# Ordering the steps of an eight-layer transformer kernel by an absolute timetable

## What was changed

The timetable is now given for each step of each of the eight layers, as differences from one event to the next. `order()` no longer chooses: it sorts all steps by their planned time, and only works out starts, banks and fillers. The limit of open units and both penalties are gone. The assumed cost of a tile change depends on the tile that is left (three values in place of one). Where TensorE was busy less than 0.7 of the last 3.4 us of the plan, a gap longer than 0.33 us (before: 0.75) is given fillers. The steps, their instructions and the emitting code are as before.

```diff
-SWITCH = 0.1
+SWITCH = (0.17, 0.09, 0.105)
-UNITS, SOON, TURN, RELOAD = 2, 0.15, 2.0, 6.0
 LEAST, MARGIN, FILLER, MOST = 0.75, 0.4, 0.225, 8
+LATELY, THIN, LEAST_THIN, MARGIN_THIN = 3.4, 0.7, 0.33, 0.1
...
-LAYER_START = (93.43, 161.02, 153.72, 527.89, 502.08, 575.15, 566.57, 604.82)
 TIMES = {
...
     for name, steps in TIMES.items():
-        seen = {}
-        for a, e in joined[name]:
-            n = seen.setdefault((a % 2, e), len(seen))
-            for step, row in enumerate(steps):
-                times[a, e, step] = LAYER_START[a] + row[n]
+        for step, row in enumerate(steps):
+            having = [(a, e) for a, e in joined[name] if step < len(PLANS[a].steps(e))]
+            times |= {(a, e, step): at for (a, e), at in zip(having, itertools.accumulate(row))}
...
-    def first_of(engine):
...
-                if e[0] in "AB":
-                    units = sorted({unit[n]: released[n] for n in range(BANKS) if unit[n] and unit[n][1][0] == e[0]}.values())
-                    if len(units) >= UNITS:
-                        start = max(start, units[len(units) - UNITS])
...
-                key = meant[x]
-                if engine == "PE" and PLANS[a].tiling(e) != tiling:
-                    key += TURN
-                if PLANS[a].table_of(e, step) not in (None, table):
-                    key += RELOAD
...
+    def busy_of_late(now):
+        since = now - LATELY
+        return sum(max(0.0, end - max(begin, since)) for begin, end in lately) / LATELY
+
+    for x in sorted(meant, key=meant.get):
+        a, e, step = x
+        plan = PLANS[a]
+        engine, us, after = plan.steps(e)[step]
...
-            if gap > LEAST and idle:
-                fill[a, e] = min(idle, key=lambda b: released[b]), min(int((gap - MARGIN) / FILLER), MOST)
+            least, margin = (LEAST_THIN, MARGIN_THIN) if busy_of_late(start) < THIN else (LEAST, MARGIN)
+            if gap > least and idle:
+                count = min(int((gap - margin) / FILLER), MOST)
+                fill[a, e] = min(idle, key=lambda b: released[b]), count
+                lately.append((start - margin - count * FILLER, start - margin))
...
-        if engine == "PE" and PLANS[a].tiling(e) != tiling:
-            tiling = PLANS[a].tiling(e)
-            us += SWITCH
+        if engine == "PE" and plan.tiling(e) != tiling:
+            us += SWITCH[tiling]
+            tiling = plan.tiling(e)
```

More of the change, by code:

```diff
@@ L15 @@
 from contextlib import ExitStack
+import collections
+import itertools
 import numpy as np
@@ L68 @@
 I32 = mybir.dt.int32
-LAYER_START = (93.43, 161.02, 153.72, 527.89, 502.08, 575.15, 566.57, 604.82)
 TIMES = {
[104 rows of a table removed]
[L178 to L181, removed]
-    "Uatt_b": ((89.11,), (-50.07,), (113.91,)),
-    "Ub": ((-214.81,), (-111.07,), (-115.9,)),
-    "Uw": ((122.98, 7.46), (87.78, -36.12), (42.82, 30.69)),
-    "Ud": ((-78.84,), (-89.78,), (-57.09,)),
-    "Ug": ((219.51, -1.91), (220.93, 196.36), (187.11, 51.16)),
-    "Us": ((341.96, 518.07, 645.97),),
-    "Ut": ((302.6, 248.88, 216.79, 126.04),),
-    "Uc": ((156.38,), (196.26,), (233.62,), (180.87,)),
-    "Ux": ((-482.7, -143.66), (-470.6, -169.44), (-465.72, -151.15), (-384.64, -145), (-409.32, -105.32)),
-    "Up": ((-50.07, -95.88, -69.76, -142.67, -322.56, -329.09),),
-    "Fg": ((-201, -173.83, -160.95, -105.34),),
-    "x": ((598.12, 887.59),),
-    "Fw": ((-199.21, -243.47),),
-    "Fq": ((421.73, 437.83),),
-    "k": ((-100.06,),),
-    "Fs": ((-10.44, 270.84),),
-    "Fx": ((562.62,),),
-    "X": ((178.15, 105.38, 797.15, 781.29),),
[220 rows of a table added]
+    "Uqkv": ((1618,), (1714,), (1884,)),
+    "Uvalues": ((720,), (1100,)),
+    "Ubq": ((2015,),),
+    "Ukpre": ((3625,),),
+    "Uatt_b": ((2625,), (2945,), (3775,)),
[17 rows of a table added]
 }
@@ L617, in order @@
 def order():
-    joined = joined_streams()
-    meant = timetable(joined)
+    meant = timetable(joined_streams())
     free = dict(FREE)
-    done, left, follows, known, rank = {}, {}, {}, {}, {}
-    for what, us in LANDED.items():
-        done[0, ("D", *what), 0] = us
-    for events in joined.values():
-        for n, (a, e) in enumerate(events):
-            for step in range(len(PLANS[a].steps(e))):
-                x = a, e, step
-                rank[x] = len(rank)
-                wanted = [y for y in PLANS[a].needs(e, step) if y[1][0] != "D"]
-                landed = [done[y] for y in PLANS[a].needs(e, step) if y[1][0] == "D"]
-                known[x] = wanted + [(a, e, step - 1)] * (step > 0), max(landed, default=0.0)
-                earlier = [events[m] + (step,) for m in range(n) if step < len(PLANS[events[m][0]].steps(events[m][1]))]
-                before = known[x][0] + earlier[-1:]
-                left[x] = len(before)
-                for y in before:
-                    follows.setdefault(y, []).append(x)
@@ L642, in order @@
-    ready = {engine: {} for engine in free}
-    for x, n in left.items():
-        if n == 0:
-            ready[PLANS[x[0]].steps(x[1])[x[2]][0]][x] = known[x][1]
-    holder, unit = [None] * BANKS, [None] * BANKS
+    done = {(0, ("D", *what), 0): us for what, us in LANDED.items()}
+    holder = [None] * BANKS
     banks, fill = {}, {}
     program = {engine: [] for engine in free}
+    lately = collections.deque(maxlen=64)
     tiling, table = 0, TABLES["Z"]
     never = 1e18
-    def first_of(engine):
-        best, starts = None, {}
-        for x, at in ready[engine].items():
-            a, e, step = x
-            wants = PLANS[a].table_of(e, step)
-            start = max(at, free[engine] + (TABLE_LOAD if wants not in (None, table) else 0.0))
-            width = PLANS[a].banks_of(e) if step == 0 else 0
-            if width:
-                start = max(start, min(max(released[n:n + width]) for n in range(BANKS + 1 - width)))
-                if e[0] in "AB":
-                    units = sorted({unit[n]: released[n] for n in range(BANKS) if unit[n] and unit[n][1][0] == e[0]}.values())
-                    if len(units) >= UNITS:
-                        start = max(start, units[len(units) - UNITS])
-            starts[x] = start
-        soonest = min(starts.values(), default=never)
-        for x, start in starts.items():
-            if start <= soonest + SOON and start < never:
-                a, e, step = x
-                key = meant[x]
-                if engine == "PE" and PLANS[a].tiling(e) != tiling:
-                    key += TURN
-                if PLANS[a].table_of(e, step) not in (None, table):
-                    key += RELOAD
-                if best is None or (key, rank[x]) < best[0]:
-                    best = (key, rank[x]), x, start
-        return soonest, best
@@ L681, in order @@
-    nexts = {}
-    changed = set(free)
-    for _ in range(len(rank)):
-        released = [0.0 if h is None else done.get(h, never) for h in holder]
-        for engine in sorted(changed | {"PE"}):
-            nexts[engine] = first_of(engine)
-        engine = min(free, key=lambda engine: nexts[engine][0])
-        _, x, start = nexts[engine][1]
-        a, e, step = x
-        _, us, after = PLANS[a].steps(e)[step]
-        width = PLANS[a].banks_of(e) if step == 0 else 0
+    def busy_of_late(now):
+        since = now - LATELY
+        return sum(max(0.0, end - max(begin, since)) for begin, end in lately) / LATELY
@@ new lines, in order @@
+    for x in sorted(meant, key=meant.get):
+        a, e, step = x
+        plan = PLANS[a]
+        engine, us, after = plan.steps(e)[step]
+        wanted = plan.needs(e, step) + [(a, e, step - 1)] * (step > 0)
+        new_table = plan.table_of(e, step)
+        start = max([free[engine] + (TABLE_LOAD if new_table not in (None, table) else 0.0)] + [done[y] for y in wanted])
+        width = plan.banks_of(e) if step == 0 else 0
+        released = [0.0 if h is None else done.get(h, never) for h in holder]
+        if width:
+            begins = [max([start] + released[n:n + width]) for n in range(BANKS + 1 - width)]
+            start = min(begins)
+            fits = [n for n, begin in enumerate(begins) if begin <= start]
+            beside = {n: sum(0 <= m < BANKS and released[m] <= start for m in (n - 1, n + width)) for n in fits}
+            first = min(fits, key=lambda n: beside[n])
+            banks[a, e] = tuple(range(first, first + width))
@@ L694, in order @@
             idle = [b for b in range(BANKS) if holder[b] is not None and released[b] <= free["PE"]]
-            if gap > LEAST and idle:
-                fill[a, e] = min(idle, key=lambda b: released[b]), min(int((gap - MARGIN) / FILLER), MOST)
-        if width:
-            fits = [n for n in range(BANKS + 1 - width) if max(released[n:n + width]) <= start]
-            beside = {n: sum(0 <= m < BANKS and released[m] <= start for m in (n - 1, n + width)) for n in fits}
-            first = min(fits, key=lambda n: beside[n])
-            banks[a, e] = tuple(range(first, first + width))
```

(24 more changed lines are left out.)

## The program it belongs to

```python
x = x + attn_a(layernorm(x))   # 16 heads of 16, causal softmax over 1024 keys, then @ Wp + bp
x = x + ffn(layernorm(x))      # (silu(x @ wg.T) * (x @ wu.T)) @ wd.T, hidden 768
x = x + attn_b(layernorm(x))   # 16 heads, each query sees a window of 64 keys
x = x + ffn(layernorm(x))

# attn_a
w = einsum('bhqd,bhkd->bhqk', q, k) / dk
w = softmax(w * mask - (1.0 - mask) * NEG_BIG, axis=-1)
a = einsum('bhqk,bhkd->bhqd', w, v)
```

## Baseline

| | before |
|---|---|
| time, median of 3 runs | 1202.73 us (1200.51 to 1209.0) |
| the profiled execution | 1202.65 us, span 1200.9 us |
| mean granted TensorE clock | 0.985 |
| TensorE matmul busy | 1096.6 us (91%), 13309 matmuls |
| TensorE weight load busy | 668.1 us (56%) |
| VectorE busy | 810.4 us (67%) |
| ScalarE busy | 739.7 us (62%) |
| GpSimd busy | 381.3 us (32%) |
| chain of waits that ended last, by engine | PE 65%, DVE 16%, ACT 7%, issue 5% |

### Its profile

One profiled execution on the slowest core, in us unless ns is written; L12 is line 12 of the kernel. 1 busy time (PEld: TensorE's weight loads), 2 busy tenths in 40 slices (PEclk: granted clock), 3 DMA queues, 4 the chain that ended last, 5 costly groups with the idle time before them and its releaser, 6 DMA issues.

```text
span 1200.9 us, 32268 instructions
## 1 busy us (share of the span) xinstructions
PE 1096.6 (91%) x13309; PEld 668.1 (56%) x13309; DVE 810.4 (67%) x1546; ACT 739.7 (62%) x1060; POOL 381.3 (32%) x385
## 2 busy tenths in 40 slices
PE   7878898999998889999999889999899898999997
PEld 5433247766773326766775234776686332477666
DVE  6798826756878853666797792675588778166552
ACT  5366783665556785476555778466646577746653
POOL 7632142123234314202324413222223332421242
PEclk9899999999999999999999999999999899999999
DMA  8610001041132000122223000103023100011201
GB/s 300 213 61 16 7 11 52 32 132 61 51 108 65 16 7 26 60 65 83 81 73 108 21 8 11 52 31 131 28 70 100 49 17 11 7 51 50 63 20 37
DMA packets 70385, 71.64 MB, mean 60 GB/s; under 512 B 26016, under 2 KB 62304, under 8 KB 69344
## 3 DMA queue, kind: packets, MB, share of 16 engines
q1 hardware_dynamic: 70240, 69.56, 17.6%
HBM read 23.60 MB, written 8.39 MB: 27 GB/s over the span
## 4 chain that ended last, share of the span: by engine, by line
PE 65%; DVE 16%; ACT 7%; issue 5%; DMA 3%; POOL 3%; SPq 0%; POOLq 0%; ACTq 0%; DVEq 0%
PE ring L1715 11%; PE ring L1747 8%; PE ring L1748 7%; PE ring L1682 6%; DVE peak L1269 5%; PE ring L1637 5%; ACT probs_causal L1470 4%; PE ring L1761 4%; PE ring L1766 3%; DVE peak_c L1269 3%; PE ring L1587 3%; DVE xn L1162 2%; PE ring L1589 2%; PE ring L1588 2%; PE ring L1607 2%
## 5 line engine op out<-in xcount | busy, mean ns | idle before, releaser
L1470 ACT ACTIVATE probs_causal<-ring 128x1024 f32<-128x1024 f32 (+1 forms) x320 | 286.2, 941 | 130.8 <-PE ring L1682 76.8
L1269 DVE TENSOR_REDUCE peak<-ring 128x2 f32<-128x1024 f32 (+5 forms) x320 | 323.3, 1031 | 55.8 <-PE ring L1637 32.9
L1682 PE MATMUL ring<-q_st,k_st 64*64 64x192 f16 (+5 forms) x2752 | 168.1, 296 | 29.6 <-ACT probs_causal L1470 17.4
L1137 POOL TENSOR_TENSOR h_lo<-h_f,h_hi 128x512 fp32r<-128x512 f32 x96 | 122.1, 1289 | 181.8 <-ACT h_hi L1504 181.5
L1715 PE MATMUL ring<-probs_causal,V 128*32 128x512 f32 (+3 forms) x1536 | 165.8, 513 | 6.1 <-POOL probs_causal L1122 4.6
L1747 PE MATMUL ring<-xf_hi,w_gu_sb 128*128 128x512 f32 x384 | 159.3, 415 | 4.4 <-DVE xf_lo L1169 3.1
L1128 POOL TENSOR_TENSOR onf<-osb,onf 128x512 f32<-128x512 f32 x64 | 81.7, 1277 | 237.4 <-DVE onf L1312 236.9
L1122 POOL TENSOR_SCALAR_AFFINE_SELECT probs_causal<-probs_causal 128x512 f32<-128x512 f32 x128 | 80.7, 634 | 226.2 <-ACT probs_causal L1470 225.8
L1748 PE MATMUL ring<-xf_lo,w_gu_sb 128*128 128x512 f32 x384 | 151.6, 395 | 0.0
L1682 PEld LDWEIGHTS ring<-q_st,k_st 64*64 64x64 f16 x2752 | 67.5, 106 | 144.6 <-ACT probs_causal L1470 68.8
L1637 PE MATMUL ring<-k_st,q_st 64*64 64x512 f16 (+7 forms) x1536 | 123.8, 340 | 25.3 <-DVE peak L1269 16.3
(11 more groups left out here) (157 smaller groups left out, 1974.3 us busy)
## 6 DMA issues: line engine op xcount, KB each, us to landing
q_st<-q_part SPq DMA_DIRECT2D x96, 128.0 KB
w_qkv<-img_qkv SPq DMA_DIRECT2D x7, 1536.0 KB, 7.6
on_lo<-onf SPq DMA_DIRECT2D x64, 128.0 KB, 2.6
k_st<-k_part SPq DMA_DIRECT2D x48, 144.0 KB, 2.1
k_st<-k_part SPq DMA_DIRECT2D x48, 128.0 KB, 2.1
y<-X SPq DMA_DIRECT2D x8, 512.0 KB, 3.0
wp_sb<-img_wp SPq DMA_DIRECT2D x7, 512.0 KB, 3.6
x_next<-in_x SPq DMA_DIRECT2D x3, 1024.0 KB, 5.4
```

The source lines that it names most:

```text
L1137: pool.tensor_tensor(h_lo[m][:], h_f[m][:], h_hi[m][:].bitcast(F32), ALU.subtract).then_inc(h_lo_done, 1)
L1269: dve.tensor_reduce(dst, scores, AX.X, ALU.max).then_inc(a_max, 1)
L1470: act.activation(in_banks(block[0:rows, n % slots], unit, w), heads_of(flat_of(a, e), unit, w)[0:rows], ACT.Exp, scale=back[a % 2]).then_i ...
L1682: last = pe.matmul(psum[BLOCK * m:BLOCK * m + BLOCK, r, per * n:per * n + w], keys[rows_of(r), head, first_key + BLOCK * m:first_key + BLO ...
```

## A guess before measuring

The prediction took TensorE to bound the kernel. From 1202.7 us it took 12 us for order, 8 us for fewer tile changes and 3 us for the clock, leaving about 1180 us, range 1160 to 1205 us.

## On the chip

About level: a run takes 0.31% less time than it did.

The changed kernel took 1200.38 us (median of 22 runs, 1196.04 to 1204.23), the kernel before 1203.57 us (median of 22, 1197.94 to 1209.01). The ratio is 0.9969, 95% interval 0.9956 to 0.9983: faster by 0.3%, where 1180 us had been forecast. The time lies inside the forecast range of 1160 to 1205 us, at its slow end, and within 1% of the kernel before, an outcome that had been given a chance of 0.20.

A forecast was written before the change was run, and what follows sets the result against it.

The forecast's parts named there:

- The bound: Whole kernel: TensorE is busy 1096.6 of 1200.9 us; idle time and fillers, 149.2 us, are the most order alone could take.
- The first term: TensorE's idle time and fillers: one sequence over all eight layers takes back about a twelfth of 149.2 us, 12 us.
- The second term: TensorE tile changes: some 90 fewer, at about 0.09 us each inside busy time, give 8 us.
- The third term: TensorE's clock, below full for only part of the span: fillers in shorter gaps give 3 us.
- Fillers in short gaps: TensorE gaps of 0.33 us: fillers save nothing themselves and can delay real work a little, counted inside the 12 us.
- The strongest way to the other side: TensorE's queue head waits where durations differ from plan; packed stretches lose 0.5 us per 50 us; 1216 us; over 1% slower: 0.12.

## Review

### Why the prediction was wrong

The direction was right and the size was not: 1180 us were forecast and 1200.38 us measured, against 1203.57 us before. Of a forecast gain of 23 us 3.2 came. The main cause is an overlap that the new order created: GpSimd's eight residual additions (2.35 us each) came to lie over VectorE's short instructions on the peaks (the row maxima of the scores), which then took up to 2.28 us in place of 0.17. TensorE waited 13.4 us in place of 3.4 us ahead of the transposes that need the peaks, and four of the eight falls of its clock to half before the last microseconds lie within 2.5 us behind one of these waits. With the additions held back behind the peaks, and nothing else altered, the changed kernel took 1190.5 us, 9.9 us less (8.4 us by the ratios to the kernel before); and the kernel before, given six such overlaps, took 1.2% longer (0.75% to 1.67%), while the same six additions beside other VectorE work cost nothing (ratio 1.0007).

The Trainium skill, page "SBUF — State Buffer", section "Who interferes with whom", states this rule: VectorE and GpSimd share one pair of SBUF ports, the one that starts first keeps it for its whole instruction, and the other is blocked; `tensor_scalar` can be of the kind that needs the pair, an instruction with two SBUF inputs contends with a GpSimd instruction that reads SBUF, and `tensor_reduce` on trn2 never contends. The traces agree on all three: 2.21 us for a `tensor_scalar` on 16 columns that ended 0.03 us after the addition, 0.55 us for the two-input instruction beside a mask, and 1.23 us, as elsewhere, for a reduction beside an addition (it reads PSUM; no reduction of SBUF lay beside one). On who is blocked, five of the 50 held instructions of the two kernels do not fit the order of starts: each is a `tensor_scalar` of the normalisation that starts 0.03 to 0.08 us ahead of the GpSimd instruction and is held all the same.

Point by point:

- The bound. The prediction took TensorE as the bound, with 149.2 us of idle time and fillers as the most that an order could take. TensorE stayed the busiest engine, but as what keeps it waiting in the thin stretches the prediction named only the reductions and exponentials. It looked at no step of VectorE other than these.
- The first term, 12 us of idle time taken back by the order. The mechanism was there: the first pass waited 8.4 us in place of 17.2, and the stretch from 50 to 100 us lost half of its idle time. But 10.0 us came back as waits ahead of the transposes, and idle time as a whole went only from 104.3 to 101.2 us (span less busy time), with 12.3 us more of fillers inside the busy time: the two together were 158.4 us in place of 149.2. This is the step that failed: it put at nothing that the new order could lay instructions beside each other that lengthen one another. The kernel's plan has a fixed duration for each step, and in these runs the durations depended on what lay beside them. By the kernel's own plan the change was worth 14.9 us; the profiled execution, one of the two slowest of its 22, lost 16.0 us more against the plan than before (11.7 us by the medians), and with the overlaps taken away 1.2 us more by the medians. Yet even then idle time and fillers together were 150.0 us: that gain lay in a shorter busy time of the real products, and by the means of the clock (0.992 against 0.985) some 6 of its 12 to 14 us are the clock, an estimate.
- The second term, some 90 tile changes fewer, 8 us. There were 774 in place of 785. At the 0.09 us that the prediction read, that is 1 us. The 90 was a guess that no row carried, and it was eight times too large.
- The third term, 3 us from the clock. It seems to have come: as a mean over the runs the granted clock was 0.988, and 0.985 in 19 runs of the kernel before, which by 9 us for 0.01 is about 3 us, nearly all of the 3.2 us that the change brought. In the profiled executions it was 0.986 after 0.985. The long fall at 50 us (0.90 over 50 us) went to 0.97, but others came, behind the held transposes (0.66 in the 5 us after the one at 373.5 us) and elsewhere (0.93 from 250 to 300 us, where it had been 1.00). With fillers put into the waits of the transposes the changed kernel took 1196.5 us at a mean clock of 0.992.
- Fillers in short gaps were said to delay real work a little. With the old rule for fillers the changed kernel took 1199.6 us, no difference that shows, at a mean clock of 0.985 in place of 0.988. So the delay may be some 3 us, as much as the clock gave back, an estimate that no run settles.
- The strongest way to the other side was said to be that TensorE waits at the head of its queue wherever real durations differ from planned ones, in every stretch a little, for 1216 us. The half of it that was right is the queue; wrong was "wherever": in between the execution follows the plan, within 0.5 us over 148 us of it (377 to 525), and few places make up the loss.

With the main cause taken away the kernel is 13.7 us faster than the one before (1204.2 us in the same comparison, to 1190.5), where its plan promised 14.9. Of the 10.5 us that still separate it from the forecast 1180 us, 7 are, by the prediction's own price, the tile changes that did not go away; the rest stays open. The other held instructions (26 are left, 21.3 us too long in all, 14 of them in the normalisation) were not tried.

### What to carry to other kernels

A plan that gives each instruction a fixed duration can be followed to half a microsecond for long stretches and still lose most of what it gains at a handful of places; compare the start of each step with its planned start, and look where the difference jumps. Look at the longest instance of each VectorE instruction and not at its mean, and see what GpSimd does in that time: here one wait, which put eight additions behind the instructions that they had covered, was worth about three times the whole reordering (9.9 us against 3.2). A wait of 2 us on TensorE can cost more than its length, since the matmuls behind it may run at half the clock, as 0.66 over the 5 us behind a wait of 2.41 us shows here. And before two profiles are compared, see where each lies among the runs of its kernel: here the 22 executions of the changed kernel spread over 8.2 us, and the change is worth 3.2.

### What the runs showed of the hardware

- A VectorE `tensor_scalar` over 16 columns took 2.28 us instead of 0.17 beside a GpSimd addition of 2.36 us, and ended 0.03 us after it; VectorE reductions out of PSUM beside the same addition kept their 1.23 us. A `scalar_tensor_tensor` with two SBUF inputs took 2.28 us in place of 0.17 beside such an addition.
- Behind an idle time of TensorE of 2.41 us the granted clock over the 5 us from 374 us was 0.66. It has two levels here, 1.2 and 2.4 GHz, so a part of these 5 us ran at the lower one. With six such overlaps in the kernel before the mean granted clock of the runs was 0.977 in place of 0.985.
- Among the 22 runs of the changed kernel the granted clock went from 0.984 to 0.992, and 0.01 more of it went with about 9 us less time.
- Thirteen more table loads on ScalarE (71 in place of 58, 1.28 us each, 16.7 us) came with the change, and ScalarE is busy for 63% only; no run changes them alone, so what they cost is not shown. Whether TensorE had 176 or 222 filler matmuls made no difference in the time that shows.
